# Turning the token integers of an eight-row tile by ScalarE and a DMA transpose, in an attention and quantised-FFN kernel

## What was changed

For tiles 0 to 13, ScalarE packs the integers of `cent` into a new bfloat16 tile `xq`, right behind their rounding at the end of iteration t + 1, and SyncE issues a DMA transpose of `xq` into `xq_t` in iteration t + 2: as the first thing in iteration 2, and later between the load of `x_in` and the first transpose of `gq`. TensorE's four transposes and VectorE's `place_tokens` stay for tiles 14 and 15 alone, in the drain. The first product waits for the DMA transpose, and `centre` for the packing in place of TensorE's transposes.

```diff
@@ -166,6 +166,8 @@
         g_last = [g[:], z[:, 0:INNER], prod_flat[1][:, 0:INNER]]
         cent_last = x_in[0]
         xq_t_last = sb("xq_t_last", [P, LB + 1, P], BF16)
+        xq = sb("xq", [P, L], BF16)
+        cent_halves = cent[:].bitcast(I16)[:, ::2]
         ps_b2 = ps_t[:].bitcast(BF16)
 
         def low_halves(tile, kb):
...
@@ -246,6 +248,8 @@
         factors_ready = sem("factors_ready")
         tokens_rounded = sem("tokens_rounded")
         xq_turned = sem("xq_turned")
+        xq_packed = sem("xq_packed")
+        xq_t_in = sem("xq_t_in")
         factors_turned = sem("factors_turned")
         xq_t_ready = sem("xq_t_ready")
         factors_t_ready = sem("factors_t_ready")
...
@@ -401,6 +405,10 @@
                 sp.dma_start_transpose(gq_t[:, half * KB // 2:(half + 1) * KB // 2, :],
                                        gq[:, half * INNER // 2:(half + 1) * INNER // 2]).then_inc(gq_t_in[half], 16)
 
+
+            def turn_tokens():
+                sp.dma_start_transpose(xq_t[:, 0:LB, :], xq[:]).then_inc(xq_t_in, 16)
+
             w1_pairs = w1.rearrange("(k u p) n -> k p u n", u=2, p=P)
             w2_pairs = w2.rearrange("(r p) (k n) -> r k p n", p=P, n=2 * L)
 
...
@@ -426,6 +434,9 @@
             def iteration(j, p, prepare, attend, first, second):
 
                 t = 2 * j + p if isinstance(j, int) else 99
+                if t == 2:
+                    sp.wait_ge(xq_packed, 1)
+                    turn_tokens()
                 if t < 3:
                     return
                 further = prepare and t != TILES - 2
...
@@ -565,20 +578,23 @@
             def transpose_factors():
                 return nc.tensor.transpose(ps_b[:, LB * P:(LB + 1) * P], factors[:], ident_bf[:])
 
-            def turn_tokens(j, p, others, ints=cent_ints):
+            def turn_tokens(j, p, ints):
                 t = 2 * j + p
                 pe.wait_ge(tokens_rounded, t + 1)
-                if others:
-                    pe.wait_ge(xq_t_ready, t)
+                pe.wait_ge(factors_t_ready, t)
+                if p == 1:
+                    pe.wait_ge(xq_t_ready, 1)
+                transpose_tokens(ints).then_inc(xq_turned, 1)
+
+            def turn_factors(j, p):
+                t = 2 * j + p
+                pe.wait_ge(factors_ready, t + 1)
+                if isinstance(j, int) and t >= TILES - 2:
+                    pe.wait_ge(xq_t_ready, t - TILES + 3)
+                elif not (isinstance(j, int) and t == 0):
                     pe.wait_ge(factors_t_ready, t)
                 if not (isinstance(j, int) and t < 2):
                     pe.wait_ge(w2_mean_ready, 1)
-                transpose_tokens(ints).then_inc(xq_turned, 1)
-
-            def turn_factors(j, p):
-                t = 2 * j + p
-                pe.wait_ge(factors_ready, t + 1)
-                pe.wait_ge(xq_t_ready, t + 1)
                 transpose_factors().then_inc(factors_turned, 1)
 
             def multiply_tokens(xq_t, bank, n, start, stop):
...
@@ -598,7 +614,7 @@
             def first_product(j, p, others, after_output):
                 t = 2 * j + p
                 banks = first_banks(j, p)
-                pe.wait_ge(xq_t_ready, t + 1)
+                pe.wait_ge(xq_t_in, 16 * (t + 1))
                 if others:
                     pe.wait_ge(g_ready, NCH * t if isinstance(j, int) and t == 1 else NCH * (t - 1) + 2)
                 if isinstance(j, int) and t == 0:
...
@@ -701,8 +717,6 @@
                     turn_weights(range(2, 3) if start == 0 else range(7, 8))
                 if start in (1, 2):
                     turn_attention(*one)
-                if first:
-                    turn_tokens(*two_, second)
                 convolve_head(*now, 1, range(2, 4))
                 if start == 0:
                     turn_weights(range(3, 4))
...
@@ -762,13 +776,13 @@
 
             def drain(j):
 
-                turn_tokens(j, 0, True)
+                turn_tokens(j, 0, cent_ints)
                 second_product(j - 1, 0, range(0, KB // 2))
                 turn_attention(j, 1)
                 second_product(j - 1, 0, range(KB // 2, KB))
                 turn_factors(j, 0)
                 first_product_last(j, 0, xq_t, range(0, 2))
-                turn_tokens(j, 1, True, cent_last_ints)
+                turn_tokens(j, 1, cent_last_ints)
                 first_product_last(j, 0, xq_t, range(2, NCH))
                 turn_factors(j, 1)
                 first_product_last(j, 1, xq_t_last, range(NCH))
...
@@ -827,7 +841,7 @@
                 t = 2 * j + p
                 act.wait_ge(neg_mean2_ready, t + 1)
                 if not (isinstance(j, int) and t == 0):
-                    act.wait_ge(xq_turned, t)
+                    act.wait_ge(xq_packed, t)
                 nc.scalar.activation(cent[:], x1[p][:], ACT.Identity, bias=neg_mean2[p][:]).then_inc(cent_ready, 1)
 
             def round_tokens(j, p, cent=cent):
...
@@ -837,6 +851,14 @@
                 act.wait_ge(cmax_ready, t + 1)
                 nc.scalar.activation(cent[:], cent[:], ACT.Identity, bias=rounder[:], scale=to_int1[p][:]
                                      ).then_inc(tokens_rounded, 1)
+
+
+            def pack_tokens(j, p):
+                t = 2 * j + p
+                act.wait_ge(tokens_rounded, t + 1)
+                if not (isinstance(j, int) and t == 0):
+                    act.wait_ge(xq_t_in, 16 * t)
+                nc.scalar.activation(xq[:], cent_halves, ACT.Copy, bias=-OFFSET).then_inc(xq_packed, 1)
 
             def place_factors(j, p, others, xq_t=xq_t):
                 t = 2 * j + p
...
@@ -955,6 +977,7 @@
                     sum_and_sign(range(9, 10))
                     place_q(*nxt, False)
                     round_tokens(*one)
+                    pack_tokens(*one)
                     return
                 if start == 2:
                     make_q(*nxt)
...
@@ -1270,10 +1294,10 @@
                                 ALU.mult, ALU.mult).then_inc(per_unit1_ready, 1)
                 make_unit(unit1[p], w_mean[:, 0:1], unit1_ready)
 
-            def place_tokens(j, p, others, xq_t=xq_t):
-                t = 2 * j + p
-                dve.wait_ge(xq_turned, t + 1)
-                if others:
+            def place_tokens(j, p, xq_t):
+                t = 2 * j + p
+                dve.wait_ge(xq_turned, p + 1)
+                if p == 0:
                     dve.wait_ge(first_ready, NCH * t)
                 v.tensor_scalar(xq_t[:, 0:LB].rearrange("p a b -> p (a b)"), ps_b[:, 0:L].bitcast(I16),
                                 OFFSET, 127.0, ALU.subtract, ALU.min).then_inc(xq_t_ready, 1)
...
@@ -1448,8 +1472,6 @@
                 if start in (1, 2):
                     residual(*one, False)
                     stats2(*one)
-                if first:
-                    place_tokens(*two_, second)
                 if attend:
                     variance2(*one)
                 if start < 2:
...
@@ -1534,7 +1556,7 @@
 
             def drain(j):
 
-                place_tokens(j, 0, True)
+                place_tokens(j, 0, xq_t)
                 largest_g(j - 1, 1, range(0, 1))
                 residual(j, 1, True)
                 stats2(j, 1)
...
@@ -1549,7 +1571,7 @@
                 dve.wait_ge(g_ready, NCH * (TILES - 2))
                 unscale_tokens(j, 1)
                 largest_g(j - 1, 1, range(1, 2))
-                place_tokens(j, 1, False, xq_t_last)
+                place_tokens(j, 1, xq_t_last)
                 largest_g(j - 1, 1, range(2, NCH))
                 combine_largest(j - 1, 1)
                 combine_squares(j - 1, 1)
```

More of the change, by code:

```diff
@@ L566, in transpose_factors @@
                 return nc.tensor.transpose(ps_b[:, LB * P:(LB + 1) * P], factors[:], ident_bf[:])
-            def turn_tokens(j, p, others, ints=cent_ints):
+            def turn_tokens(j, p, ints):
                 t = 2 * j + p
                 pe.wait_ge(tokens_rounded, t + 1)
-                if others:
-                    pe.wait_ge(xq_t_ready, t)
-                    pe.wait_ge(factors_t_ready, t)
-                if not (isinstance(j, int) and t < 2):
-                    pe.wait_ge(w2_mean_ready, 1)
+                pe.wait_ge(factors_t_ready, t)
+                if p == 1:
+                    pe.wait_ge(xq_t_ready, 1)
                 transpose_tokens(ints).then_inc(xq_turned, 1)
@@ L580, in turn_factors @@
                 pe.wait_ge(factors_ready, t + 1)
-                pe.wait_ge(xq_t_ready, t + 1)
+                if isinstance(j, int) and t >= TILES - 2:
+                    pe.wait_ge(xq_t_ready, t - TILES + 3)
+                elif not (isinstance(j, int) and t == 0):
+                    pe.wait_ge(factors_t_ready, t)
+                if not (isinstance(j, int) and t < 2):
+                    pe.wait_ge(w2_mean_ready, 1)
                 transpose_factors().then_inc(factors_turned, 1)
@@ L620, in first_product_last @@
                 if chunks[0] == 0:
```

(4 more changed lines are left out.)

## The program it belongs to

```python
def _L0_xattn_ref(k, v, q, ssm_kernel, D, head_dim):      # k = v = ctx, q = layernorm(x)
    kv = jnp.einsum('bhil,bhjl->bijhl', k_, v_)
    y = irfft(rfft(kv) * rfft(ssm_kernel))[..., :L]       # causal convolution along L = 512
    out = y + kv * D[None, None, None, :, None]
    return jnp.einsum('bijhl,bhil->bjhl', out, q_)        # then put back to (8, 256, 512)

def activation_quant(x):
    scale = 127.0 / jnp.clip(jnp.max(jnp.abs(x), axis=-1, keepdims=True), EPS_Q)
    return jnp.clip(jnp.round(x * scale), -128, 127) / scale

def bit_linear(x, w, b, dim_in):
    x_q = activation_quant(simple_rms_norm(x, dim_in))    # the token integers
    w_q = jnp.sign(w) * jnp.mean(jnp.abs(w))
    return jnp.einsum('bsd,od->bso', x_q, w_q) + b

x = x + _L0_xattn_ref(ctx, ctx, _layernorm(x), ssm_kernel, D, 8)
h = gelu(bit_linear(_layernorm(x), w1, b1, 512))
x = x + bit_linear(h, w2, b2, 2048)
```

## Where the time went without the edit

| what | value |
|---|---|
| time, median of 3 runs | 349.71 us (348.49 to 350.32) |
| time of the profiled execution | 350.13 us |
| its span in the profile | 348.4 us |
| TensorE (PE) busy | 316.9 us, 91% |
| VectorE (DVE) busy | 291.6 us, 84% |
| ScalarE (ACT) busy | 245.3 us, 70% |
| GpSimd (POOL) busy | 238.1 us, 68% |
| TensorE's share of the chain that ended last | 71% |

### Its profile

The page is one execution under the profiler, slowest core; times in us unless marked ns, Lnnn a source line. Parts: engine busy times, 40 slices in busy tenths (PEclk is TensorE's granted clock), DMA queues, the critical chain, the costliest instruction groups (busy, mean ns, idle before and its releaser), DMA issues.

```text
span 348.4 us, 6281 instructions
## 1 busy us (share of the span) xinstructions
PE 316.9 (91%) x1604; PEld 204.8 (59%) x1604; DVE 291.6 (84%) x730; ACT 245.3 (70%) x432; POOL 238.1 (68%) x330
## 2 busy tenths in 40 slices
PE   1799777769999999999999999999999999998974
PEld 0576555346675757575766667575747575653432
DVE  3589898968789897979797979989797979699872
ACT  3497956496868778786858686868877785844951
POOL 4354969558687878786978878787878786654320
PEclk9999999898999999999999999999999999999998
DMA  5999799208663544637181726263554622220112
GB/s 163 295 361 321 195 282 188 91 0 173 150 132 93 129 113 94 147 72 169 34 202 35 164 76 129 82 140 101 110 131 90 151 62 60 52 41 2 30 32 60
DMA packets 53953, 43.14 MB, mean 124 GB/s; under 512 B 38348, under 2 KB 38384, under 8 KB 53936
## 3 DMA queue, kind: packets, MB, share of 16 engines
q1 hardware_dynamic: 53936, 42.95, 49.5%
HBM read 29.73 MB, written 4.29 MB: 98 GB/s over the span
## 4 chain that ended last, share of the span: by engine, by line
PE 71%; DVE 17%; POOL 4%; issue 3%; ACT 3%; DMA 1%; SPq 0%; DVEq 0%; ACTq 0%; POOLq 0%
PE ps_y L542 38%; PE ps_f L647 12%; PE ps_f L586 6%; PE ps_y L586 6%; POOL prod L1033 2%; DVE folded_head L1201 2%; DVE gmaxs L1285 2%; DVE z L1190 2%; PE ps_t L509 2%; PE ps_t L556 2%; PE ps_t L520 2%; DVE folded_head L1202 1%; DVE w1s L1389 1%; DVE z L1184 1%; PE ps_f L594 1%
## 5 line engine op out<-in xcount | busy, mean ns | idle before, releaser
L542 PE MATMUL ps_y<-prod,band 128*128 128x288 f32 x640 | 170.9, 417 | 6.3 <-POOL prod L1033 4.6
L542 PEld LDWEIGHTS ps_y<-prod,band 128*128 128x128 f32 x640 | 118.9, 194 | 37.3 <-DMA band<-kern_reversed 5.0
L1033 POOL TENSOR_TENSOR prod<-c_ext 128x1024 f32<-128x1024 f32 x31 | 73.8, 2403 | 7.8 <-ACT c_ext L796 7.7
L1041 POOL TENSOR_TENSOR folded_head<-folded_head 128x352 f32<-128x352 f32 (+1 forms) x62 | 50.4, 834 | 27.7 <-DVE folded_head L1202 27.7
L1184 DVE TENSOR_TENSOR z<-ps_y,q_ext 128x384 f32<-128x384 f32 x64 | 35.4, 553 | 25.9 <-PE ps_y L542 24.6
L647 PE MATMUL ps_f<-w2s,gq_t 128*128 128x512 bf16 x208 | 47.2, 379 | 0.0
L1190 DVE TENSOR_TENSOR z<-ps_y,q_ext 128x512 f32<-128x512 f32 x64 | 43.5, 680 | 0.0
L881 ACT ACTIVATE g<-g,rounder,to_int 128x1024 f32<-128x1024 f32 x27 | 33.3, 1235 | 4.9 <-DVE to_int L1252 4.9
L1285 DVE TENSOR_REDUCE gmaxs<-g 128x1 f32<-128x512 f32 x56 | 34.8, 674 | 1.2 <-ACT g L856 1.2
L1201 DVE TENSOR_TENSOR folded_head<-z 128x704 f32<-128x704 f32 x32 | 35.8, 1118 | 0.0
L865 ACT ACTIVATE w_dump<-g 128x512 bf16<-128x512 f32 x56 | 34.9, 628 | 0.0
(11 more groups left out here) (167 smaller groups left out, 503.2 us busy)
## 6 DMA issues: line engine op xcount, KB each, us to landing
band<-kern_reversed SPq DMA_DIRECT2D x32, 256.0 KB, 3.8
w_stage<-in_L_ffn_w SPq DMA_DIRECT2D x10, 512.0 KB, 8.8
c_in<-in_ctx SPq DMA_DIRECT2D x16, 256.0 KB, 3.7
x_in<-in_x SPq DMA_DIRECT2D x16, 256.0 KB, 3.6
x_res<-in_x SPq DMA_DIRECT2D x16, 256.0 KB, 4.1
out<-y_out SPq DMA_DIRECT2D x16, 256.0 KB, 2.9
y_out<-in_L_ffn_w SPq DMA_DIRECT2D x2, 512.0 KB, 7.8
gq_t<-in_L_ffn_w SPq DMA_DIRECT2D x2, 512.0 KB, 8.4
```

Source lines behind the costliest of these rows:

```text
L542: last = nc.tensor.matmul(ps_y[lb][:, SKIP:NPR], band[p][:, head, at:at + P], prod[p][:, mb, head, SKIP:], start=(mb == 0), stop=(mb == lb))
L1033: pe_.tensor_tensor(*products_of(p, half), ALU.mult).then_inc(prod_ready[half], 1)
L1041: pe_.tensor_tensor(into, into, other, ALU.add).then_inc(sum_step, 1)
```

## Forecast, written ahead of the run

The prediction took TensorE to bound the kernel from about iteration 4 on. From 349.7 us it took off 3.1 for the token transposes and added 1.7 for the start, about 348.3 us, range 346.2 to 351.6 us.

## Timing with the edit

The kernel now needs 0.55% less time.

| what | before | after |
|---|---|---|
| time, median | 350.0 us (6 runs, 348.49 to 350.32) | 347.78 us (6 runs, 347.22 to 348.37) |
| ratio, 95% interval | | 0.9945 (0.9921 to 0.9969) |
| time of the profiled execution | 350.13 us | 347.34 us |
| span | 348.4 us | 345.5 us |
| TensorE busy | 316.9 us | 313.0 us |

What follows compares the result with a forecast made beforehand.

Steps and rivals of the forecast that it cites:

- the four token transposes: On TensorE's chain, from about iteration 4: 0.22 us per iteration comes off, 14 times, 3.1 us.
- VectorE's eviction: Eviction of the token transposes on VectorE: not on the chain, so removing it earns nothing.
- Hidden in the steady part: Steady iterations: packing of about 0.6 us fits ScalarE's 0.63 us idle; the DMA transpose lands 1.9 us before the first product.
- The feared late landing: DMA transpose lands 2.5 us or more late, TensorE waits some 0.6 us in 12 iterations: about 353 us; slower outcome 0.19.
- The start cost: Iterations 2 and 3: late transpose of tile 0 and packing ahead of placing c, together 1.0 to 2.2 us.
- the DMA transpose of tile 0 in iteration 2: Behind the w2 transposes, it lands at about 63 us; first product began at 61.45, so some 1.6 us are lost.
- the absorption: At the start: later waits might absorb the some 1.6 us lost in iteration 2.
- the packing of tile 1 ahead of the placing of c in iteration 3: ScalarE is late there, TensorE waiting 3.20 us for c, so a packing of 0.6 us is paid in full.

Runs made afterwards that it cites:

- second set: The changed kernel itself run once more, beside the kernel before on one chip: 347.57 us, ratio 0.9924 (0.9903 to 0.9945).

## Review

### Why the prediction was right, and which of its terms were off

The measured 347.8 us (347.6 in a second set) lies 0.5 us from the forecast of 348.3, inside its range, and the mechanism of the gain is the one that it named. Its terms were less good. The forecast was a change of -3.1 + 1.7 = -1.4 us from 349.7 us, the median of three runs of the kernel before; six runs gave 350.0 us, and the measured change is -2.2 us, and -2.6 us in the second set. So the change was larger than the forecast says, and 0.3 us of the closeness come from the starting point alone.

**The main cause: 0.28 us of TensorE in each steady iteration.** The prediction said that TensorE alone bounds the kernel from about iteration 4 on, and that the four token transposes are worth their time on the chain. That held: the iteration fell from 18.75 to 18.47 us. With four transposes that nothing reads put back on TensorE, and the tokens still coming by DMA, it was 18.75 us again and the kernel took 351.34 us against 347.57 beside it. The Trainium skill, "VectorE: DVE Perf Modes", sections "The three transpose paths" and "Rules for kernel authors", gives 390 ns for a 128x128 bf16 transpose on TensorE and 1309 ns by DMA, and advises TensorE where a PSUM destination will do. As latencies the trace agrees with the order: here four blocks landed 3.4 us after issue by DMA, while on TensorE they cost the chain 0.28 us. But the latency isn't the price. TensorE's 0.28 us were on the chain and the DMA's 3.4 us were not, so on this kernel the measurement decides for the slower path.

**That term was sized too small.** It was taken as 0.22 us, the four transposes' own share of the chain, times 14, 3.1 us. The slot was worth 0.28 us: the convolution around it also ran 0.06 us shorter without the interruption (1.46 + 3.45 us in two pieces, 4.85 us in one). 14 x 0.28 is 3.9 us.

**VectorE's eviction was worth nothing, as said.** With an operation of 0.41 us put back in its place on VectorE the iteration stayed at 18.47 us and the kernel took 348.12 us, not distinguishable from the changed kernel. VectorE was 84% busy in it, and in the steady iterations TensorE still waited for it nowhere.

**Hidden in the steady part, as said.** The packing took 0.63 us, exactly the time that ScalarE had sat idle before it placed c, and the idle time is gone. The DMA transpose landed a median of 3.4 us after issue where 3.8 was assumed, about 2.3 us ahead of the first product. The feared late landing, 2.5 us or more behind the estimate, didn't come: the longest of the 14 took 4.3 us. The sum given for that case was wrong besides: waits of 0.6 us in 12 iterations on top of 348.3 us make 355.5 us, not 353. The Trainium skill, "Advanced Engine Details and Errata", section "X-Bar Transpose (TRN2)", says that transposing DMAs are as fast as regular ones. By the landing times the trace agrees roughly: 3.4 us for the tokens' transpose of 128 KB and 3.2 us for one of gq of 256 KB, 3.6 us for a load of x of 256 KB.

**The start cost: one of its two steps failed.** 1.7 us were put down for two things. The larger was the DMA transpose of tile 0 in iteration 2, which stands behind the transposes of w2 and lands after the first product wants it. It did come late: the first product of iteration 2 began at 62.36 us instead of 61.45. But the next thing that TensorE did, turning c, waited for ScalarE in either kernel, and began at 67.70 us against 67.64. Of 0.9 us lost, 0.06 were left. This is the step that failed; the prediction had named the absorption only as an exception. The other was the packing of tile 1 ahead of the placing of c in iteration 3. That was paid in full, as said: from turning c to turning the attention output TensorE took 8.10 us before the change and 8.76 us after it, 0.66 us more, and 8.10 us again with tile 1 packed behind the placing of c.

In the profiled executions the account closes with these. The slot freed in iteration 2 earned nothing, because TensorE waited for ScalarE right behind it; thirteen slots of 0.28 us are 3.6 us, less 0.66 and 0.06, and the span went from 348.4 to 345.5 us, 2.9 us less. By the medians the gain is only 2.2 and 2.6 us, so the start took 1.3 to 1.7 us off the 3.9 us of fourteen slots. The part of this that the profiles don't show stays open; it is of the size by which the starts of two executions of the changed kernel differ (0.6 us at the second product of iteration 3). That 1.7 us came near it is luck, as most of it had been put on tile 0.

**A limit that was not seen: when gq lands in iteration 3.** In SyncE's queue the token transpose takes 1.28 us of issue ahead of three transposes of w2 and the two of gq, and what releases them, ScalarE's packing of gq, comes 0.7 us later too. So the second transpose of gq was issued at 87.06 us instead of 85.24. In the changed kernel that was just early enough: its second product in iteration 3 ran for 3.68 us, against 3.61 before the change. So little was left to win ahead of it. When the packing of tile 1 was moved from ahead of the placing of c to ahead of the packing of gq, TensorE turned the attention output at 75.73 us instead of 76.46, and the kernel still took 347.23 us (one run) with a span of 345.4 against 345.5 us: the transpose of gq was issued at 86.84 us and landed at 91.1 us, and the second product waited for it. With the four unread transposes put back on TensorE it landed later still, at 92.7 us, and that wait is in the 1.2 us (by the medians) by which this kernel was slower than the one before. Not tried was another order in SyncE's queue in iteration 3, nor a kernel without the packing there, so how much the queue alone holds is open.

The sum thus came close with a gain taken 0.8 us too small (3.1 against 3.9 us) and a cost whose size was about right but whose larger part lay elsewhere than said. The two errors didn't cancel.

### What to carry to other kernels

Price a piece of work on a saturated engine by its slot in the chain, together with what its neighbours lose by being interrupted, and not by how fast the alternative is: a path that took 3.4 us instead of 0.28 won, since it had 2.3 us to spare. Work that only fills another engine's share, here VectorE's 0.41 us, is worth nothing until something waits for it. In the filling of a pipeline look for the limit behind the limit, the issue queue too: one added transfer delays everything that is issued after it, and work moved off one path can stand on the next one, with no gain at all.

### What the hardware showed that was not expected

- Issuing a DMA transpose took nearly the same time for half the size: 1.28 us for 128x512 bf16 (tokens) and 1.31 us for 128x1024 (gq). On this queue the smaller transpose cost as much issue time as the larger.
- ScalarE packed 512 columns in 0.63 us and 1024 in 1.06 us, so by an estimate from these two about 0.2 us of each doesn't depend on the size.
- TensorE's granted clock in iterations 2 and 3 differed between executions of one kernel. From 68 to 76 and from 76 to 84 us it was on average 1.00 and 0.79 before the change, 0.79 and 0.79 in one profile of the changed kernel and 1.00 and 0.79 in the other, and 0.79 and 1.00 in the kernel that packed tile 1 late, so the clock's lower level (1.2 of 2.4 GHz) held for part of one or both stretches. From 68 to 76 us TensorE had been busy for 4.17, 5.66, 4.26 and 5.85 us in these four. What decided whether the lower level held from 76 us on isn't settled by these runs.
